# The front of a gated attention and expert block, with values, roots, statistics and GpSimd's share in another order

## The edit

Seven things change. The values: the first two are made after the second turning of block 0, and the others within the attention of blocks 0 and 1 and at the end of block 0, in other banks of PSUM. The roots: block 1's input is measured before the attention of block 0 instead of after it. The statistics: in blocks 1 and 2 those of the next input, and in all blocks those of the block's own result, are taken tile by tile between the residuals. GpSimd: it makes all 24 low parts of the first split, before its blocks, and multiplies the shares by the weights in blocks 0 to 2; the marks done jointly by VectorE at the end of block 3 (`LAST_BY_DVE`) go from 5 tiles to 2. `weigh_choice` and `route_exps` stand earlier in a block. Fewer warming matmuls are issued before and after the picks. The order of the first loads and of the small weights changes, and the block of engine programs is opened with `no_gpsimd_drain`.

```diff
-LAST_BY_DVE = 5
+LAST_BY_DVE = 2
-BY_DVE = SPLITS // 2
-WARM_PICK = 36
-WARM_EXPS = 26
+WARM_PICK = 8
+WARM_EXPS = 22
-WARM_VALUES = 8
+        def v_ps(n):
+            return ps[:, (4 if n < 2 else 2) + n % 2, 0:DE]
-        block = whole.enter_context(nc.Block())
+        block = whole.enter_context(nc.Block(no_gpsimd_drain=True))
...
+            load_x(1)
             load_xt(1)
-            load_x(1)
...
+            def share_rows(b):
+                pool.wait_ge(gated, b + 1)
+                pool.tensor_tensor(rows[b % 2][:, :, D:DE], shares[:],
+                                   w_gated[:].unsqueeze(2).broadcast_to([P, NT, E]), ALU.mult
+                                   ).then_inc(shares_ready, 1)
-            pool.wait_ge(first_split_hi, PIECES)
-            per = (SPLITS - BY_DVE) // 3
+            for c in range(SPLITS):
+                pool.wait_ge(first_split_hi, c * SPLIT // PIECE + 1)
+                cols = slice(c * SPLIT, (c + 1) * SPLIT)
+                last = pool.tensor_tensor(w_lo[0][:, cols], w_raw[:, cols], w_hi[0][:, cols].bitcast(F32),
+                                          ALU.subtract)
+            last.then_inc(first_split, 1)
             for b in range(NB):
                 if b > 0:
                     mark_tokens(b - 1)
-                pool.wait_ge(x2_made, NT * (b + 1))
-                if b < 3:
-                    for c in range(BY_DVE + b * per, BY_DVE + (b + 1) * per):
...
+                if b == 1:
+                    pool.wait_ge(v_made, 2 * NB)
+                if b > 0:
+                    share_rows(b - 1)
                 normalise(b)
...
             for a in range(NB):
+                if a > 0:
+                    route_exps(a - 1)
                 router_scores(a, 0)
...
-                if a == 0:
-                    copy_values(0)
                 copy_turned(a, 0)
...
+                if a == 0:
+                    copy_value(0)
+                    copy_value(1)
                 copy_turned(a, 2)
                 copy_turned(a, 3)
                 if a == 0:
                     split_first(1)
-                    for b in range(1, NB):
-                        copy_values(b)
-                if a > 0:
-                    route_exps(a - 1)
-                    step_columns(a - 1, range(NT))
+                    copy_value(2)
+                    copy_value(3)
+                else:
+                    step_columns(a - 1, range(NT // 2))
+                    if a == 1:
+                        copy_value(6)
+                    step_columns(a - 1, range(NT // 2, NT))
+                    if a == 1:
+                        copy_value(7)
                 if a + 1 < NB:
                     guess(0, var1, guess1, a + 1)
                 guess(1, var2, guess2, a)
+                if a == 0:
+                    copy_value(4)
+                    copy_value(5)
...
                     dve.wait_ge(gate_made, 1)
-                else:
-                    find_slots(a - 1)
-                    if a + 1 < NB:
-                        dve.wait_ge(x_loaded[a + 1], 16)
-                        measure(0, x_e[a + 1], range(NT))
-                        find_variance(0, var1)
-                scale_attention(a)
-                dve.wait_ge(router_read, NG * (a + 1))
-                done = 0
-                for t in range(NT):
-                    if a == 0:
-                        for c in range(done, BY_DVE * (t + 1) // NT):
-                            last = split_first(c)
-                        done = c + 1
-                    residual(a, t)
-                if a == 0:
-                    last.then_inc(first_split, 1)
                     dve.wait_ge(x_loaded[1], 16)
                     measure(0, x_e[1], range(NT))
                     find_variance(0, var1)
                 else:
+                    find_slots(a - 1)
                     weigh_choice(a - 1)
-                if a > 0 and a + 1 < NB:
+                scale_attention(a)
+                dve.wait_ge(router_read, NG * (a + 1))
+                ahead = 0 < a < NB - 1
+                for t in range(NT):
+                    residual(a, t)
+                    if ahead:
+                        measure(0, x_e[a + 1], [t])
+                    if t > 0:
+                        dve.wait_ge(x2_made, NT * a + t)
+                        measure(1, x_e[a], [t - 1])
+                if ahead:
+                    find_variance(0, var1)
+                dve.wait_ge(x2_made, NT * (a + 1))
+                measure(1, x_e[a], [NT - 1])
+                find_variance(1, var2)
+                choose(a)
+                if a + 1 < NB:
                     newton(0, guess1, a + 1, rstd1[(a + 1) % 2]).then_inc(rstd1_ready, 1)
-                dve.wait_ge(x2_made, NT * (a + 1))
-                measure(1, x_e[a], range(NT))
-                find_variance(1, var2)
-                if a == 0:
-                    newton(0, guess1, 1, rstd1[1]).then_inc(rstd1_ready, 1)
-                choose(a)
...
+                    if a == 0 and i == 1:
+                        value(0)
+                        value(1)
...
                     attention(a, t)
-                    if t == OB - 1:
+                    if a < 2 and t in (1, 3):
+                        value((2, 6)[a] + t // 2)
+                    elif a >= 2 and t == OB - 1:
                         keep_warm(WARM_TILE, listing=a > 1)
...
                 if a == 0:
-                    for b in range(1, NB):
-                        values(b)
-                    pe.wait_ge(v_ready, 2 * NB)
+                    value(4)
+                    value(5)
```

More of the change, by code:

```diff
@@ L72 @@
 WARM_GATHER = 44
-WARM_VALUES = 8
-CTX0 = 0
-WK0 = CTX0 + KC * NB * LC
-WQ0 = WK0 + KC * D
+WQ0 = 0
 WVT0 = WQ0 + KC * D
-SMALL = WVT0 + KC * D
+WK0 = WVT0 + KC * D
+CTX0 = WK0 + KC * D
+SMALL = CTX0 + KC * NB * LC
 class Steps:
@@ L223, in build @@
         prep = ExitStack()
-        prep_in = sb("prep_in", [P, SMALL], F32, prep)
-        wv_e = sb("wv_e", [P, KC, DE], F32, prep)
         wq_c = sb("wq_c", [P, KC, D], F32, prep)
@@ L237, in build @@
         bv_b = sb("bv_b", [P, KC, P], F32, prep)
+        prep_in = sb("prep_in", [P, SMALL], F32, prep)
+        wv_e = sb("wv_e", [P, KC, DE], F32, prep)
         bv_row = sb("bv_row", [P, DE], F32, prep)
         prep.close()
-        rows = [sb(f"rows{n}", [P, NT, DE], F32, att) for n in range(2)]
+        rows = [sb("rows0", [P, NT, DE], F32, att)]
         low_hot = sb("low_hot", [P, 2 * NT, P], F16, att)
         col_step = sb("col_step", [P, 2 * NT, COLS], F16, att)
+        rows.append(sb("rows1", [P, NT, DE], F32, att))
         att.close()
@@ L333, in build @@
         shares_ready = sem("shares_ready")
+        gated = sem("gated")
         slots_ready = sem("slots_ready")
@@ L367, in small_w @@
             return prep_in[:, o:o + KC * D].rearrange("p (k n) -> p k n", k=KC)
-        ctx = prep_in[:, CTX0:WK0].rearrange("p (k n) -> p k n", k=KC)
+        ctx = prep_in[:, CTX0:SMALL].rearrange("p (k n) -> p k n", k=KC)
         wk, wq, wvt = small_w(WK0), small_w(WQ0), small_w(WVT0)
@@ L405, in load_xt @@
                 sp.dma_start(xt[b % 2][:], xt_v[:, :, b, :]).then_inc(xt_loaded[b], 16)
-            sp.dma_start(prep_in[:, 0:WQ0], w_small[:, 0:WQ0]).then_inc(ctx_loaded, 16)
+            sp.dma_start(prep_in[:, WK0:], w_small[:, WK0:]).then_inc(ctx_loaded, 16)
             sp.dma_start(prep_in[:, WQ0:WVT0], w_small[:, WQ0:WVT0]).then_inc(wq_loaded, 16)
@@ L410, in _ @@
             load_xt(0)
-            sp.dma_start(prep_in[:, WVT0:], w_small[:, WVT0:]).then_inc(wv_loaded, 16)
+            sp.dma_start(prep_in[:, WVT0:WK0], w_small[:, WVT0:WK0]).then_inc(wv_loaded, 16)
             sp.dma_start(wv_e[:, :, 0:D], wv.rearrange("p (k n) -> p k n", k=KC)).then_inc(wv_loaded, 16)
             load_raw(w_experts[0], 0)
+            load_x(1)
             load_xt(1)
-            load_x(1)
             load_raw(w_experts[0], 1)
@@ L440, in _ @@
             store_x2(2)
-            sp.wait_ge(first_split, 2)
+            sp.wait_ge(first_split, 1)
             load_raw(w_experts[1], 0)
@@ L826, in split_first, with copy_value @@
                     act.copy(w_hi[0][:, cols], w_raw[:, cols]).then_inc(first_split_hi, 1)
[L828 to L831, removed]
+            def copy_value(n):
+                act.wait_ge(v_made, n + 1)
+                act.copy(v_ext[0:CH, n, :], v_ps(n)[0:CH]).then_inc(v_ready, 1)
             for m in range(KC):
@@ L1015, in weigh_choice @@
                 dve.wait_ge(route_exped, b + 1)
+                if b > 0:
+                    dve.wait_ge(shares_ready, b)
                 step.mark(dve.tensor_reduce(e_sum[:], ex[:], AX.X, ALU.add))
@@ L1024, in weigh_choice @@
                 step.settle()
-                step.mark(dve.tensor_scalar(w_gated[:], w_first[:], gate[:, 1:2], None, ALU.mult))
-                step.settle()
-                if b >= 2:
```

(55 more changed lines are left out.)

## The program it belongs to

```python
Q = layernorm(x) @ Wq + bq;  K = ctx @ Wk + bk;  V = ctx @ Wv + bv
attn = softmax(where(mask == 0, -1e9, Q @ K.T / sqrt(256)))
x = x + tanh(g_xattn[0]) * (attn @ V)
xt = layernorm(x)
scores = softmax(xt @ Wr.T)
k_scores, k_ids = top_k(scores, 2)
k_w = k_scores / (k_scores.sum(-1) + eps)
h = relu(xt @ Wg[e].T) * (xt @ Wu[e].T)
x = x + tanh(g_ffn[0]) * sum_e combine[:, e] * (h @ Wd[e].T)
```

## Baseline

| | us |
|---|---|
| median of 3 runs (782.62 to 783.47) | 783.12 |
| profiled execution | 782.73 |
| its span | 780.9 |
| TensorE matmul busy | 742.7 (95%) |
| VectorE busy | 480.9 (62%) |
| GpSimd busy | 401.0 (51%) |
| ScalarE busy | 343.1 (44%) |

### Its profile

How to read it: one execution, slowest core, us unless ns; L and a number is a source line. 1 busy time by engine, 2 the same in 40 slices (tenths; PEclk the granted TensorE clock), 3 DMA queues, 4 the chain that set the end, 5 groups by cost and what they waited for, 6 DMA issues and landing times.

```text
span 780.9 us, 15599 instructions
## 1 busy us (share of the span) xinstructions
PE 742.7 (95%) x5349; PEld 708.5 (91%) x5349; DVE 480.9 (62%) x1190; ACT 343.1 (44%) x830; POOL 401.0 (51%) x533
## 2 busy tenths in 40 slices
PE   8999898699999999999999999999999999999990
PEld 6767776389999999999999999999999999999990
DVE  5468986935656656656765565665766566566440
ACT  2616336123544535444544454454554455455330
POOL 1018568566654544654645355354664464565453
PEclk9999999789999999999999999999999999999995
DMA  8930324410213413333231121343223424122111
GB/s 316 345 109 2 110 101 172 165 43 22 41 33 96 117 35 72 92 107 103 41 109 35 34 41 30 99 122 110 42 41 109 116 42 116 35 39 38 35 35 20
DMA packets 28015, 65.78 MB, mean 84 GB/s; under 512 B 3552, under 2 KB 21088, under 8 KB 25408
## 3 DMA queue, kind: packets, MB, share of 16 engines
q1 hardware_dynamic: 13280, 44.02, 15.5%
q0 software_dynamic: 13968, 20.68, 15.0%
q10 hardware_dynamic: 720, 0.46, 0.3%
HBM read 47.45 MB, written 17.70 MB: 83 GB/s over the span
## 4 chain that ended last, share of the span: by engine, by line
PE 77%; POOL 3%; DVE 3%; issue 2%; DMA 1%; ACT 0%; POOLq 0%
PE ps L1265 24%; PE ps L1266 24%; PE ps L1267 24%; PE ps L1454 2%; DMA out_padded<-y_sb,add_idx 1%; PE ps L1364 1%; POOL low_hot L507 1%; PE ps L1275 1%; DVE stats L932 1%; POOL rows L497 1%; POOL y_sb L651 0%; POOL out_padded L622 0%; DVE rows L1029 0%; PE ps L1273 0%; DVE sc L957 0%
## 5 line engine op out<-in xcount | busy, mean ns | idle before, releaser
L1265 PE MATMUL ps<-xt_hi,w_hi 128*128 128x384 f32 (+1 forms) x864 | 271.0, 314 | 1.4 <-DVE xt_lo L1224 1.3
L1266 PE MATMUL ps<-xt_lo,w_hi 128*128 128x384 f32 (+1 forms) x864 | 268.0, 310 | 0.0
L1267 PE MATMUL ps<-xt_hi,w_lo 128*128 128x384 f32 (+1 forms) x864 | 267.7, 310 | 0.0
L883 ACT CAST ht_hi<-ht 128x384 fp32r<-128x384 f32 (+1 forms) x216 | 99.8, 462 | 198.0 <-DVE ht L1214 197.9
L1219 DVE TENSOR_TENSOR ht_lo<-ht,ht_hi 128x384 fp32r<-128x384 f32 (+1 forms) x216 | 111.9, 518 | 101.5 <-ACT ht_hi L883 99.7
L1265 PEld LDWEIGHTS ps<-xt_hi,w_hi 128*128 128x128 f32 x864 | 163.2, 189 | 2.6 <-issue 2.1
L1266 PEld LDWEIGHTS ps<-xt_lo,w_hi 128*128 128x128 f32 x864 | 163.2, 189 | 0.0
L1267 PEld LDWEIGHTS ps<-xt_hi,w_lo 128*128 128x128 f32 x864 | 163.0, 189 | 0.0
L1214 DVE SCALAR_TENSOR_TENSOR ht<-ps,u_sb 128x384 f32<-128x384 f32 (+1 forms) x216 | 105.8, 490 | 84.7 <-PE ps L1267 82.8
L1266 PE MATMUL ps<-w_lo,ht_hi 128*128 128x256 f32 x544 | 153.5, 282 | 0.0
L1267 PE MATMUL ps<-w_hi,ht_lo 128*128 128x256 f32 x544 | 153.3, 282 | 0.0
(11 more groups left out here) (211 smaller groups left out, 725.9 us busy)
## 6 DMA issues: line engine op xcount, KB each, us to landing
w_raw<-in_w_experts SPq DMA_DIRECT2D x16, 1536.0 KB, 6.9
rows_dram<-rows SPq DMA_DIRECT2D x4, 1056.0 KB, 4.1
x_e<-in_x SPq DMA_DIRECT2D x4, 1024.0 KB, 14.4
xt<-in_x_t SPq DMA_DIRECT2D x4, 1024.0 KB, 10.2
out_padded<-x_e SPq DMA_DIRECT2D x4, 1024.0 KB, 7.0
block_rows<-rows_dram,gather_idx POOLq DMA_INDIRECT x84
out_padded<-y_sb,add_idx POOLq DMA_INDIRECT x68, 3.8
prep_in<-in_w_small SPq DMA_DIRECT2D x1, 872.0 KB, 4.7
```

What stands on the lines that cost most here:

```text
L883: act.copy(ht_hi[c % RING][:, cols], ht[c % 2][:, cols]).then_inc(h_split_hi[c], 1)
L1265: pe.matmul(o, lhs[0], rhs[0], start=first, stop=False)
L1266: pe.matmul(o, lhs[0], rhs[1], start=False, stop=False)
L1267: return pe.matmul(o, lhs[1], rhs[0], start=False, stop=last)
```

## Forecast, written ahead of the run

The prediction took VectorE's chain from scores to roots and picks to pace the front, the first 164 us. From 783 us it took 27 (front) and 2 (drain) and gave back 3: 757 us, range 748 to 768.

## Timing with the edit

Faster: a run takes 3.7% less time than it did.

The changed kernel took 753.74 us (753.04 to 754.62, four runs) beside 783.13 us before: a ratio of 0.9626, 95% interval 0.9609 to 0.9642, or 29.4 us less. The span of the profiled execution went from 780.9 to 752.5 us, 28.4 us less.

What follows compares the result with a forecast made beforehand.

Steps and rivals of the forecast that it cites:

- Block 0, forecast 12 us: Block 0: measuring block 1 early, spreading values and taking twelve splits off VectorE bring block 1's scores near 48 instead of 60.6 us.
- Block 1, forecast 5 us: Block 1: statistics in VectorE's waits save 3 us net, the share product's move 3 us, values and warming take about 1 back.
- about 1 us for values 6 and 7: Block 1: values 6 and 7 and the queue of warming matmuls were to take about 1 us back.
- Block 2, forecast 6 us: Block 2: statistics in VectorE's waits save 3 us net, and the share product's move to GpSimd saves 3 us more.
- the 3 that I counted: Blocks 1 and 2: statistics fall into residuals' 0.40 us waits for TensorE, 3 us net since a tile then needs about 1.1 us.
- The other 3 us: Blocks 1 and 2: the share product, 3.06 us on VectorE, goes to GpSimd and saves 3 us more.
- Block 3, forecast 4 us: Block 3: with one group of statistics and no such slow share product, 4 us saved.
- The end, forecast 2 us: Kernel's end: opening without GpSimd's drain acts on the 9.0 us after the last additions are issued and saves 2 us.
- The 3 us that I gave back: Against the gain: GpSimd's 24 splits can hold up VectorE, and its marks and shares may become the pace; 3 us lost.
- The forecast of the front: First 164 us, the four blocks in a row: 27 us saved in sum, before the 3 us given back.
- The way to the other side: Experts: shorter warming keeps the clock at its lower level while GpSimd paces every block; 786 us; slower given 0.05.

## Review

### Why the prediction was right

The forecast was 757 us, and 753.74 us were measured. The main cause of the gain is in block 0: block 1's inverse root stood on ScalarE behind the copies of all the later values, and VectorE waited 7.20 us for it. The change shortened that block from 39.84 to 26.08 us. With the values alone put back into their old row the kernel took 760.36 us instead of 753.74, VectorE waited 10.18 us for the root, and block 0 took 37.02 us. Two other causes are nearly as large: with the statistics alone put back into groups the kernel took 759.99 us, and with the drain of GpSimd alone put back 759.13 us.

The sum, term by term:

- **Block 0, forecast 12 us, measured 13.8.** The mechanism was as told, and its parts can be weighed: putting back the values lengthens block 0 by 10.9 us, the late measuring of block 1's input by 3.5 us, the grouped statistics by 2.1 us, the splits by 1.2 us. They overlap, so they do not add up to 13.8. For the whole kernel the late measuring cost 2.5 us, since TensorE had caught up by then.
- **Block 1, forecast 5 us, measured 1.6.** The mis-sized term is what the values take back there. I took about 1 us for values 6 and 7, which TensorE makes in that block's attention, together with the queue of warming matmuls; with all values put back into their old row, block 1 was 3.6 us shorter. Then it stood at 23.62 us, 5.2 less than the 28.87 before, the same gain as block 2's. Only about 1.9 of the 3.6 us are values 6 and 7. The other 1.7 come before the first residual, because TensorE still has values 4 and 5 and warming matmuls to do when block 1 begins: with block 1's input measured late, so that block 1 began later, it took 25.55 us instead of 27.23 with values 6 and 7 still in it.
- **Block 2, forecast 6 us, measured 5.2, from other causes than I named.** The statistics are worth 2.5 us there, near the 3 that I counted. The other 3 us I gave to the product of the experts' shares and their weights, which moved from VectorE to GpSimd. That step was wrong: put back on VectorE, the product took 0.22 us and the kernel 752.70 us, no slower. What had stretched it to 3.06 us in the kernel before were four of GpSimd's splits of the first expert's weights beside it, 2.77 us long; in block 3, where GpSimd made no splits, the old kernel's product took 0.23 us. So it was the early splits that brought this gain: with the splits put back and the product left on GpSimd, block 2 was 2.0 us longer, because the splits now held up another small operation of VectorE, 2.15 us instead of 0.17. Both put back together were not tried. The Trainium skill, "SBUF — State Buffer", section "Who interferes with whom", says that VectorE and GpSimd share a pair of SBUF ports, and that an operation of VectorE with two SBUF inputs, or in a mode that uses both its ports, is blocked while a GpSimd instruction that reads SBUF has them. The trace agrees with it in kind for the product, which has two inputs in SBUF (3.06 us); that the other operation, with one input, ran in such a mode (2.15 us) no run shows. In length the trace shows more than one instruction of GpSimd: both stayed held until the last of four splits had ended (81.90 against 81.82 us, and 96.38 against 96.35).
- **Block 3, forecast 4 us, measured 3.6.** The statistics are 2.1 us of it. The weighing, which now stands before the attention, was not tried alone.
- **The end, forecast 2 us, measured 5.3.** The drain was under-sized. The stretch from the last issue to the end went from 9.61 to 4.34 us and back to 9.66 us with the drain.
- **The 3 us that I gave back were not seen.** I gave them back because GpSimd, with all the splits, might hold up VectorE or become the pace. It waits for VectorE before it normalises in every block of the changed kernel (2.18 to 8.24 us), so it was never the pace.

The forecast of the front, 27 - 3 = 24 us, met the 24.5 us by which the first expert begins earlier, but partly by luck: block 1 came 3.4 us short and blocks 2 and 3 together 1.2, while block 0 brought 1.8 us more and the 3 us given back were not lost. What was missing from the sum was mostly the drain's 3.3 us more.

The way to the other side, a lower clock carried into the experts, did not come about: the stretch before the experts was granted 0.83 of full speed instead of 0.67, and the experts 1.00, the upper level (2.4 GHz), in both kernels; they took 600.39 us, and 599.66 before. The shorter warming, the marks moved from VectorE to ScalarE and the order of the loads were not tried alone.

### What to carry to other kernels

Look at what stands ahead, on its engine, of a small operation on which another engine waits: two activations of 0.2 us each held block 1 for 7 to 10 us, because six copies whose data came late stood before them. When an operation is far slower in one place than in another (3.06 against 0.23 us), look at what GpSimd does beside it before moving the operation; moving GpSimd's work away was the cure here. Work taken off an engine is worth little in a stretch where that engine has waits anyway (twelve splits of 0.41 us put back on VectorE lengthened block 0 by 1.2 us), and a stretch can be longer through work that another engine carries into it, so price both block by block.

### What the runs showed that I had not expected

- GpSimd's drain at the end of the block is worth 5.3 us of a span of 750 us, with nothing of GpSimd's after its last issue in the profile.
- Four short operations of GpSimd in a row (2.77 us) held an operation of VectorE on 128 x 8 numbers for 2.15 us. In the block before, beside four more, it ran twice: 0.17 us in the midst of them, and 0.31 us at their end. What decides which one is held, these runs do not settle.
- Values that TensorE had still to make when block 1 began, with the warming matmuls behind them, cost that block 1.7 us, nearly as much as the two values in its attention (1.9 us). Measuring its input late lengthened block 0 by 3.5 us and gave these 1.7 us back.
